# Twelve wider warm-up matmuls, an earlier split of the down weights, and the last output in halves, in a one-core audio tower kernel

## The chip, the cores and the metric

The kernel runs on one core of a Trainium2 chip. The metric is the device time of one execution in microseconds (us); lower is better. The time of a version is the median of its executions.

## The reference

64 clips of 125 frames with 256 features go through three parts. In numpy terms:

```python
pair = concat(x[:, 0:124:2], x[:, 1:124:2], axis=-1)        # 64 x 62 x 512
h = layernorm(tanh(pair @ Wd.T + bd) @ Wp.T + bp) * gamma + beta
h = h + attention(layernorm(h))                             # 16 heads, latent keys and values of width 64
z = layernorm(h)
u = sigmoid(z @ Wu + bu)
for i in 1..4:                                              # expert (s + i - 1) % 4 for position s
    out += where(ceil(4 u) >= i, u / i, 0) * (relu(z @ W1[e] + b1[e]) @ W2[e] + b2[e])
h = h + out                                                 # 64 x 62 x 256
```

`Wd` (512 x 512) are the down weights. The kernel computes all four experts, with 1024 hidden features each, for every position.

## The kernel before

**Tiling.** Two clips of 62 positions make a tile of 124 rows (on the partitions 0 to 61 and 64 to 125), so there are 32 tiles; `resid` holds all of them, 256 columns each. The first stage and the keys and queries work on pairs of tiles (248 columns). A product in float32 is made of three matmuls: both operands are split into a rounded high part and the remainder (`_hi` by ScalarE with a copy, `_lo` by VectorE or GpSimd with a subtraction), and `split_product` (L1096 to L1099) adds hi*hi, hi*lo and lo*hi.

**Stages.** The steps `s` from 0 to 39 are a software pipeline written out by hand: each engine has a function `step(s)` that lists its own instructions in the order in which they run, and the engines meet only in counting semaphores. In step `s` there are parts of the first stage (`hidden`, the 512 x 512 product and its tanh; `front_end`, the projection, one tile at a time), the attention of tile `s-4` and its neighbours, and first units of the experts. After the last step comes the rest of the experts: units of 128 hidden features for a chunk of four tiles (496 columns). `first_layer(i)` is 6 matmuls of 496 columns, ScalarE and VectorE make `fh_hi` and `fh_lo` of the result, and `second_layer(i)` is 12 matmuls of 256 columns, three for each of the four tiles. They alternate, with the first layer three units ahead.

**The start.** SyncE issues all loads in one queue, in the order of the code (L385 to L413); the load of the third input pair, `load_x(2)` (L407), waits until the four `hidden` products of the first pair are done. TensorE begins with 36 matmuls of 128 columns on a tile of ones (L1374 to L1376, `WARM`), and then `hidden(0)`. That waits for the low parts of the first down weights (`wd_lo_ok`) and of the first input (`x0_lo_ok`). `hidden(gi)` of the first pair uses two banks in turn and so also waits for the tanh of product `gi-2` (`h_ok`, L1105). Ahead of its first step ScalarE splits the inputs and the down weights in this order (L811 to L817):

```python
split_x0(0); split_wd(0); split_x0(1); split_wd(1)
split_x(1)
split_wd(2); split_wd(3)
```

(the calls stand one to a line in the code). Then its step 0 has `hidden(0)`, `hidden(1)`, `split_wp` (L618: the projection weights and biases), `hidden(2)` and `hidden(3)`, each a tanh (L645) and a rounded copy (L648). A tanh waits for the low part of product `gi-2` (`hT_lo_ok`, L644). VectorE makes the low parts of the down weights (L837) and of the projection weights (L843). GpSimd has `split_x(1)` (L501) first, then `hidden_lo(0)` (L514), seven memsets, and `hidden_lo(1)`, (2), (3). The first `front_end` (L1123) waits for all four low parts.

**The end.** The last two units are numbers `end-2` and `end-1`. After the second layer of the last unit, VectorE adds four tiles to `resid` (`add_output`, L881), and SyncE stores them when all four are added (`store`, L454 to L461). Each of the 8 chunks is stored by four DMAs: for each clip of a tile the rows 0 to 47 and the rows 48 to 61, with four tiles each. A row of one tile is 1 KB and is not next to another tile's in DRAM. The kernel ends when all stores have landed (L484).

Of the kernel before, what the change touches and what calls it, by code (L numbers as in the profile page):

```python
# [11 lines left out]
P = 128  # L12
CLIPS, FRAMES, D = 64, 125, 256
S = FRAMES // 2
HALF = 64
TILES = CLIPS // 2
# [8 lines left out]
CHUNKS, TPC = 8, TILES // 8  # L25
# [11 lines left out]
DENSE = Y_END + 4  # L37
LAST_STEP = TILES + 7
EARLY = 6
WARM = 36  # L40
SPARSE = FAST + 2


# [1 line left out]
SEQ = [(0, True, p) for p in range(_ahead)]  # L45
# [5 lines left out]
UNITS = [(n, f) for n, (_, pair, _) in enumerate(SEQ) for f in range(KT // 2 if pair else KT)]  # L51
FIRST_UNIT = [UNITS.index((n, 0)) for n in range(len(SEQ))] + [len(UNITS)]
TILES_OF = [2 if pair else TPC for _, pair, _ in SEQ]
TILES_BY = [sum(TILES_OF[:n]) for n in range(len(SEQ) + 1)]
CHUNK_UNIT = FIRST_UNIT[PAIR_SEQ]
DENSE_UNIT = 2 * (DENSE - 8) + 1
LINEAR = DENSE_UNIT + 4 * (LAST_STEP - DENSE) + 3
# [15 lines left out]
def turned_groups(s):  # L73

    if s < FAST:
        return [KF * s + i for i in range(4)]
    g = KF * FAST + 2 * (s - FAST)
    return [g, None, None, g + 1] if g < GROUPS else [None] * 4
# [23 lines left out]

def y_bank(t):
    return 3 if t >= 2 * FAST else 7 if t in (1, 3, 5) else 1 if t == 2 * FAST - 1 else 0


def at_bank(n):
# [18 lines left out]
def build(nc, xT, wdT, bdT, wpT, bp, gamma, beta, wq_in, wkT, wvT, wo_in, wdown_in, wupk_in, wupv_in,  # L126
          w12, b1T_in, b2, wu, bu, c_ident, c_decay, c_headmask, c_gate, out):
    ctx = ExitStack()
    with ctx:
        def sem(name):  # L130
            return ctx.enter_context(nc.semaphore(name))

        def sb(name, shape, dt=F32, stack=None):
            return (stack or ctx).enter_context(nc.sbuf_tensor(name, shape, dt))
# [4 lines left out]
        resid = sb("resid", [P, TILES, D])  # L139
# [16 lines left out]
        psum = ctx.enter_context(nc.psum_tensor("psum", [P, 8, 512], F32))  # L156
# [44 lines left out]
        ones = sb("ones", [P, P], F32R, pa)  # L201
# [95 lines left out]
        g_exp, g_step, w_ok = sem("g_exp"), sem("g_step"), sem("w_ok")  # L297
        f1_sum, f_ok, f_hi_ok, f_lo_ok, f2_sum = (sem(s) for s in ("f1_sum", "f_ok", "f_hi_ok", "f_lo_ok", "f2_sum"))
        y_added, b2_added, stored = sem("y_added"), sem("b2_added"), sem("stored")

        def after(eng, s, count):
            if count > 0:
# [5 lines left out]
        def tile_rows(t):  # L308
            return resid[:, t, :]
# [57 lines left out]
        def ps_e(n):  # L367
            if SEQ[n][1]:
                return psum[:, 1, :].rearrange("p (j d) -> p j d", j=2)
            b = 1 if (n - PAIR_SEQ) % 2 else 3  # L370
            return psum[:, b:b + 2, :].rearrange("p b (j d) -> p (b j) d", j=2)
# [8 lines left out]
        def _(sp):  # L380
# [73 lines left out]
            def store(n):  # L454
                sp.wait_ge(y_added, TILES_BY[n + 1])
                c = SEQ[n][2]
                o = out.rearrange("(c j h) t d -> c h t j d", j=TPC, h=2)[c]
                r = resid[:, TPC * c:TPC * (c + 1), :]
                for half in range(2):
                    for a, b in ((0, 48), (48, S)):  # L460
                        sp.dma_start(o[half, a:b], r[HALF * half + a:HALF * half + b, :, :]).then_inc(stored, 16)  # L461
# [18 lines left out]

            for n in range(PAIR_SEQ, len(SEQ)):
                chunk(n)
            store(len(SEQ) - 1)
            sp.wait_ge(stored, 16 * 4 * CHUNKS)  # L484

        @block.gpsimd
# [113 lines left out]
        def _(act):  # L600
            def split_wd(g):
                act.wait_ge(ld_wd[g], 16)
                nc.scalar.activation(wdT_hi[:, g, :, :].rearrange("p k c -> p (k c)"), wd_raw[:, g, :], ACT.Copy).then_inc(wd_hi_ok, 1)

            def split_x(p):
                if p is None:
                    return
                raw, hi, lo = x_cols(p)
                act.wait_ge(x_in[p % 2], 16 * ((p + 1) // 2))
                after(act, h_sum, KF * (p - 1))  # L610
                nc.scalar.activation(hi, raw, ACT.Copy).then_inc(x_hi_ok, 1)
# [200 lines left out]
            split_wd(0)  # L812
            split_x0(1)
            split_wd(1)
            split_x(1)
            split_wd(2)
            split_wd(3)  # L817
            for s in range(LAST_STEP + 1):
                step(s)

            for i in range(LINEAR + 1, len(UNITS)):
                ffn_hidden(i)
                n, e, pair, c, f = unit(i)
# [10 lines left out]
        def _(dve):  # L834
# [37 lines left out]

            def add_output(n):
                e, t0 = SEQ[n][0], first_tile(n)
                dve.wait_ge(f2_sum, FIRST_UNIT[n + 1])
                if n < PAIR_SEQ:
                    dve.wait_ge(w_ok, t0 // 2 + 1)
                after(dve, b2_added, bias_count(n))
                for j in range(TILES_OF[n]):
                    t = t0 + j  # L880
                    nc.vector.scalar_tensor_tensor(out=tile_rows(t), in0=ps_e(n)[:, j, :], scalar=w_gate[:, e, t:t + 1], in1=tile_rows(t),  # L881
                                                   op0=ALU.mult, op1=ALU.add).then_inc(y_added, 1)

# [199 lines left out]
            for i in range(LINEAR + 1, len(UNITS)):  # L1083
                n, e, pair, c, f = unit(i)
# [10 lines left out]
        def _(pe):  # L1095
# [44 lines left out]
            def first_layer(i):  # L1140
                if i is None:
                    return
                n, e, pair, c, f = unit(i)
                after(pe, f_lo_ok, f_before(i) + 1)
                if i == 0:
                    pe.wait_ge(y_cent, 2 * FAST - 1)
                    pe.wait_ge(h1_ok, FAST - 5)
                if f == 0:
                    if not pair:
                        pe.wait_ge(x2_back[(n - PAIR_SEQ) % 2], 32 * ((n - PAIR_SEQ) // 2 + 1))  # L1150
                    elif e:
                        pe.wait_ge(x2_pair_back[c % 2], 32 * (c // 2 + 1))
                    else:
                        pe.wait_ge(x2_lo_ok, 2 * (c + 1))
                    if n == 0:
                        pe.wait_ge(we0_lo_ok, PARTS // 2)
                    elif e:
                        pe.wait_ge(we_lo_ok, PARTS * (e - 1) + PARTS // 2)
                w_hi = we_hi[e % 2][:, 0:WCOLS].rearrange("p (k f) -> p k f", k=KD)
                w_lo = we_lo[e % 2][:, 0:WCOLS].rearrange("p (k f) -> p k f", k=KD)  # L1160
                hi, lo = x2_of(n)
                for g in range(2 if pair else 1):
                    ft = 2 * f + g if pair else f
                    dst = ps_f(i)[:, PC * g:PC * (g + 1)] if pair else ps_f(i)
                    for k in range(KD):
                        last = split_product(dst, w_hi[:, k, ft * P:(ft + 1) * P], w_lo[:, k, ft * P:(ft + 1) * P],
                                             hi[:, k, :], lo[:, k, :], k == 0, k == KD - 1)
                last.then_inc(f1_sum, 1)

            def second_layer(i):  # L1170
                if i is None or i < 0:
                    return
                n, e, pair, c, f = unit(i)
                pe.wait_ge(f_lo_ok, i + 1)
                if i == 0:
                    pe.wait_ge(y_cent, 2 * FAST)
                    pe.wait_ge(h1_ok, FAST - 4)
                if f == 0:
                    after(pe, y_added, TILES_BY[n - 1 if n > PAIR_SEQ + 1 else min(n, PAIR_SEQ)])
                    if n == 0:  # L1180
                        pe.wait_ge(we0_lo_ok, PARTS)
                    elif e:
                        pe.wait_ge(we_lo_ok, PARTS * e)
                w_hi = we_hi[e % 2][:, WCOLS:].rearrange("p (k d) -> p k d", k=KT)
                w_lo = we_lo[e % 2][:, WCOLS:].rearrange("p (k d) -> p k d", k=KT)
                for g in range(2 if pair else 1):
                    ft = 2 * f + g if pair else f
                    for j in range(TILES_OF[n]):
                        b = (2 * g + j) * 2 if pair else 2 * j
                        hi = fh_hi[:, i % SLOTS, b:b + 2, :].rearrange("p b t -> p (b t)")  # L1190
                        lo = fh_lo[:, i % SLOTS, b:b + 2, :].rearrange("p b t -> p (b t)")
                        last = split_product(ps_e(n)[:, j, :], hi, lo, w_hi[:, ft, :], w_lo[:, ft, :],
                                             ft == 0 and j % 2 == 0, ft == KT - 1 and j % 2 == 1)
                last.then_inc(f2_sum, 1)

            def project(n5):
                if not tile_in(n5):
# [175 lines left out]

            pe.wait_ge(zeroed, 6)  # L1374
            for _ in range(WARM):
                nc.tensor.matmul(psum[:, 7, 0:P], ones[:, :], ones[:, :], start=True, stop=True)  # L1376
            for s in range(LAST_STEP + 1):
                step(s)
            first_layer(LINEAR + 1)
            first_layer(LINEAR + 2)  # L1380
            for i in range(LINEAR, len(UNITS)):
                second_layer(i)
                if i + 3 < len(UNITS):
                    first_layer(i + 3)


_INS = ['x', 'L0_tok_Wd', 'L0_tok_bd', 'L0_tok_Wp', 'L0_tok_bp', 'L0_tok_gamma', 'L0_tok_beta', 'L0_attn_Wq',
# [53 lines left out]
```

## Time and profile before

| | us |
|---|---|
| median of 3 executions | 1093.29 (1090.81 to 1094.43) |
| the profiled execution, its own time | 1093.37 |
| its span in the trace | 1091.5 |
| TensorE busy | 1052.7 (96% of the span) |
| VectorE, ScalarE, GpSimd busy | 644.2, 607.2, 288.4 |
| DMA | 29518 packets, 58.58 MB, 54 GB/s over the span |
| mean granted TensorE clock | 0.99 |

The span is the stretch that the trace covers; times in the rows count from its start. The profiled execution's own time is 1.87 us longer than its span. A busy TensorE in these views means that a matmul was in flight; how fast it worked shows in the distance of one matmul from the next. In views by stretch, "DMA share" is the mean busy share of the core's 16 DMA engines, from the time that packets took; packets can overlap, so it can pass 1.

### The profile page before, as it was taken

What the parts mean: (1) busy time and instruction counts of PE and PEld (TensorE: products, weight loads), DVE (VectorE), ACT (ScalarE), POOL (GpSimd) and SP (SyncE); (2) the same over time, 40 slices, a digit from 0 to 9 for tenths busy, and PEclk for the clock granted to TensorE, in tenths of its full rate; (3) what the DMA queues carried; (4) which work ended last, traced back from release to release, by engine and by line L of the source; (5) the groups of instructions that cost most, each with busy time, mean ns of one, the idle gap of its engine ahead of it and who ended that gap; (6) DMA issues with size and microseconds to landing.
All of it is one profiled execution on the core that took longest, in us unless ns stands there. A gap on an engine that the chain in (4) does not pass through costs nothing.

```text
span 1091.5 us, 23424 instructions
## 1 busy us (share of the span) xinstructions
PE 1052.7 (96%) x9468; PEld 988.1 (91%) x9468; DVE 644.2 (59%) x1313; ACT 607.2 (56%) x1272; POOL 288.4 (26%) x352
## 2 busy tenths in 40 slices
PE   9888899999999998899999999999999999999997
PEld 8888899999999987799999999999999999999997
DVE  4577688877877877777654332245555654344333
ACT  5665677666677656666655445444444444444443
POOL 4676544454555434432220011000000000000000
PEclk9999999999999998999999999999999999999999
DMA  7111001111110013012012111221121111123221
GB/s 222 51 65 57 20 21 39 39 39 39 39 40 1 21 58 116 20 41 96 21 39 76 38 38 41 104 83 38 38 75 39 38 38 38 57 74 96 56 57 38
DMA packets 29518, 58.58 MB, mean 54 GB/s; under 512 B 3426, under 2 KB 19812, under 8 KB 28388
## 3 DMA queue, kind: packets, MB, share of 16 engines
q1 hardware_dynamic: 29412, 57.08, 16.2%
q8 instruction: 76, 1.25, 0.5%
q14 instruction: 30, 0.25, 0.1%
HBM read 44.88 MB, written 12.19 MB: 52 GB/s over the span
## 4 chain that ended last, share of the span: by engine, by line
PE 82%; DVE 8%; POOL 6%; ACT 2%; issue 2%; DVEq 0%; ACTq 0%; POOLq 0%
PE psum L1097 25%; PE psum L1098 24%; PE psum L1099 24%; PE psum L1292 2%; POOL x_lo L501 1%; PE psum L1266 1%; PE psum L1327 1%; DVE fh_lo L870 1%; DVE probs L1005 1%; POOL hT_lo L514 1%; DVE row_max L1000 1%; PE psum L1339 1%; POOL probs L548 1%; PE psum L1376 1%; POOL h_rstd L586 1%
## 5 line engine op out<-in xcount | busy, mean ns | idle before, releaser
L870 DVE TENSOR_TENSOR fh_lo<-psum,fh_hi 128x496 fp32r<-128x496 f32 x256 | 172.3, 673 | 337.6 <-ACT fh_hi L666 336.7
L1097 PE MATMUL psum<-we_hi,fh_hi 128*128 128x256 f32 x1024 | 289.6, 283 | 3.5 <-DVE fh_lo L870 3.4
L1099 PE MATMUL psum<-we_hi,fh_lo 128*128 128x256 f32 x1024 | 288.4, 282 | 0.0
L1098 PE MATMUL psum<-we_lo,fh_hi 128*128 128x256 f32 x1024 | 288.4, 282 | 0.0
L662 ACT ACTIVATE psum<-psum,b1T 128x496 f32<-128x496 f32 x168 | 108.9, 648 | 246.1 <-PE psum L1099 246.1
L1097 PE MATMUL psum<-x_hi,we_hi 128*128 128x248 f32 (+1 forms) x688 | 232.9, 338 | 5.9 <-DVE fh_lo L870 5.9
L1098 PE MATMUL psum<-x_lo,we_hi 128*128 128x248 f32 (+1 forms) x688 | 229.9, 334 | 0.0
L1099 PE MATMUL psum<-x_hi,we_lo 128*128 128x248 f32 (+1 forms) x688 | 229.3, 333 | 0.0
L1097 PEld LDWEIGHTS psum<-we_hi,fh_hi 128*128 128x128 f32 x1024 | 193.9, 189 | 11.9 <-DVE fh_lo L870 4.8
L1098 PEld LDWEIGHTS psum<-we_lo,fh_hi 128*128 128x128 f32 x1024 | 193.6, 189 | 6.0
L1099 PEld LDWEIGHTS psum<-we_hi,fh_lo 128*128 128x128 f32 x1024 | 194.2, 190 | 0.0
L666 ACT ACTIVATE fh_hi<-psum 128x496 fp32r<-128x496 f32 x256 | 150.2, 587 | 8.2
L1097 PEld LDWEIGHTS psum<-x_hi,we_hi 128*128 128x128 f32 x688 | 131.5, 191 | 15.7 <-DVE fh_lo L870 9.0
L1099 PEld LDWEIGHTS psum<-x_hi,we_lo 128*128 128x128 f32 x688 | 131.2, 191 | 13.0
L1098 PEld LDWEIGHTS psum<-x_lo,we_hi 128*128 128x128 f32 x688 | 131.6, 191 | 6.2
L660 ACT ACTIVATE psum<-psum,b1T 128x248 f32<-128x248 f32 x176 | 70.3, 440 | 106.3 <-PE psum L1099 106.1
L526 POOL TENSOR_TENSOR we_lo<-we_raw,we_hi 128x512 fp32r<-128x512 f32 x24 | 31.7, 1321 | 317.0 <-ACT we_hi L676 317.0
L548 POOL TENSOR_TENSOR probs<-probs,decay 128x992 f32<-128x992 f32 x32 | 74.5, 2329 | 44.0 <-DVE probs L975 43.9
L1097 PE MATMUL psum<-x_hi,wdT_hi 128*128 128x248 f32 x256 | 74.4, 291 | 1.2 <-ACT hT L645 1.2
L1098 PE MATMUL psum<-x_lo,wdT_hi 128*128 128x248 f32 x256 | 72.5, 283 | 0.0
L1099 PE MATMUL psum<-x_hi,wdT_lo 128*128 128x248 f32 x256 | 72.2, 282 | 0.0
L514 POOL TENSOR_TENSOR hT_lo<-hT,hT_hi 128x248 fp32r<-128x248 f32 x64 | 45.7, 718 | 72.0 <-ACT hT_hi L648 72.0
(145 smaller groups left out, 1806.5 us busy)
## 6 DMA issues: line engine op xcount, KB each, us to landing
x_hi<-x_spill SPq DMA_DIRECT2D x21, 496.0 KB, 3.6
x_lo<-x_spill SPq DMA_DIRECT2D x21, 496.0 KB, 4.4
x_raw<-in_xT_dram SPq DMA_DIRECT2D x15, 496.0 KB, 3.4
we_raw<-in_w_dram SPq DMA_DIRECT2D x6, 1024.0 KB, 7.3
x_spill<-x_hi SPq DMA_DIRECT2D x16, 248.0 KB, 2.5
x_spill<-x_lo SPq DMA_DIRECT2D x16, 248.0 KB, 2.7
out_dram<-resid SPq DMA_DIRECT2D x16, 192.0 KB
resid<-in_w_dram SPq DMA_DIRECT2D x2, 1024.0 KB, 6.3
```

The lines of the kernel that those rows point to most:

```text
L501: nc.gpsimd.tensor_tensor(lo, raw, hi.bitcast(F32), ALU.subtract).then_inc(x_lo_ok, 1)
L514: nc.gpsimd.tensor_tensor(hT_lo[:, p % 2, g, :, 0:S], hT[:, gi % 2, :].rearrange("p (b t) -> p b t", t=S), hT_hi[:, p % 2, g, :, 0:S].bitc ...
L526: nc.gpsimd.tensor_tensor(we_lo[e % 2][:, part(i)], we_raw[:, part(i)], we_hi[e % 2][:, part(i)].bitcast(F32), ALU.subtract).then_inc(we_l ...
L548: nc.gpsimd.tensor_tensor(probs[:, n4 % 2, :, 0:S], probs[:, n4 % 2, :, 0:S], decay[:, :].unsqueeze(1).broadcast_to([P, HEADS, S]), ALU.mu ...
L660: last = nc.scalar.activation(ps_f(i)[:, PC * g:PC * (g + 1)], ps_f(i)[:, PC * g:PC * (g + 1)], ACT.Relu, bias=b1T[:, col:col + 1])
L662: last = nc.scalar.activation(ps_f(i), ps_f(i), ACT.Relu, bias=b1T[:, col:col + 1])
L666: nc.scalar.activation(fh_hi[:, i % SLOTS, :, 0:S], ps_f_clips(i), ACT.Copy).then_inc(f_hi_ok, 1)
L870: nc.vector.tensor_tensor(fh_lo[:, i % SLOTS, :, 0:S], ps_f_clips(i), fh_hi[:, i % SLOTS, :, 0:S].bitcast(F32), ALU.subtract).then_inc(f_l ...
L1097: nc.tensor.matmul(dst, lhs_hi, rhs_hi, start=first, stop=False)
L1098: nc.tensor.matmul(dst, lhs_hi, rhs_lo, start=False, stop=False)
L1099: return nc.tensor.matmul(dst, lhs_lo, rhs_hi, start=False, stop=last)
L1292: last = nc.tensor.transpose(ps_pT[:, h // 4, (h % 4) * P:(h % 4 + 1) * P], probs[:, n5 % 2, 2 * h:2 * h + 2, :].rearrange("p e k -> p (e ...
```

## The change

It has three parts. `WARM` falls from 36 to 12, and each warm-up matmul streams the ones four times over (512 columns and a whole bank of PSUM, where it was 128). ScalarE splits the down weights 2 and 3 ahead of the second input pair. The last chunk ends in halves: the second layers of the last two units are done for the tiles 0 and 1 of both units, then for the tiles 2 and 3 of both; VectorE adds the first two tiles when the new semaphore `f2_half` says so; and SyncE stores two tiles at a time, by two DMAs of all 62 rows of a clip. The function `light` is added and never called.

```diff
-WARM = 36
+WARM = 12
...
+def light(s):
+    return turned_groups(s)[0] is None and s < DENSE
...
 (SyncE, after the last chunk's loads)
-            store(len(SEQ) - 1)
+            o = out.rearrange("(c j h) t d -> c h t j d", j=TPC, h=2)[CHUNKS - 1]
+            for g in range(2):
+                sp.wait_ge(y_added, TILES_BY[len(SEQ) - 1] + 2 * g + 2)
+                for half in range(2):
+                    t = TILES - TPC + 2 * g
+                    sp.dma_start(o[half, :, 2 * g:2 * g + 2, :], resid[HALF * half:HALF * half + S, t:t + 2, :]).then_inc(stored, 16)
 (ScalarE)
             split_wd(1)
-            split_x(1)
             split_wd(2)
             split_wd(3)
+            split_x(1)
 (VectorE, add_output)
-                dve.wait_ge(f2_sum, FIRST_UNIT[n + 1])
+                if n < len(SEQ) - 1:
+                    dve.wait_ge(f2_sum, FIRST_UNIT[n + 1])
+                else:
+                    dve.wait_ge(f2_half, 2)
...
+                    if n == len(SEQ) - 1 and j == 2:
+                        dve.wait_ge(f2_sum, FIRST_UNIT[n + 1])
 (TensorE)
-            def second_layer(i):
+            def second_layer(i, tiles=None, done=None):
...
-                    for j in range(TILES_OF[n]):
+                    for j in tiles or range(TILES_OF[n]):
...
-                last.then_inc(f2_sum, 1)
+                last.then_inc(done or f2_sum, 1)
...
             for _ in range(WARM):
-                nc.tensor.matmul(psum[:, 7, 0:P], ones[:, :], ones[:, :], start=True, stop=True)
+                nc.tensor.matmul(psum[:, 7, :].rearrange("p (a b) -> p a b", a=4), ones[:, :], ones[:, :].unsqueeze(1).broadcast_to([P, 4, P]),
+                                 start=True, stop=True)
...
-            for i in range(LINEAR, len(UNITS)):
+            end = len(UNITS)
+            for i in range(LINEAR, end - 2):
                 second_layer(i)
-                if i + 3 < len(UNITS):
+                if i + 3 < end:
                     first_layer(i + 3)
+            for tiles, last_done in ((range(2), f2_half), (range(2, TPC), f2_sum)):
+                for i in (end - 2, end - 1):
+                    second_layer(i, tiles, last_done)
```

## Rows read from the trace of the kernel before

**Rows 1.** The page: busy time, share and instructions by engine.

```profile
PE 1052.7 (96%) x9468; PEld 988.1 (91%) x9468; DVE 644.2 (59%) x1313; ACT 607.2 (56%) x1272; POOL 288.4 (26%) x352
```

**Rows 2.** TensorE in order of time: start, duration, instruction, the wait before it.

```profile
1.48 7.94 PE L1376 MATMUL psum<-ones 128*128 128x128 f32 x36 [1.48 <-POOL eps L493]
9.22 0.52 PE L1097 MATMUL psum<-x_hi,wdT_hi 128*128 128x248 f32 x1
```

**Rows 3.** Stretches: length, busy us of PE, PEld, DVE, ACT, POOL, clock, DMA share, GB/s.

```profile
13.00:14.00 1.00, 1.00 (x6) 1.00 (x6) 1.00 (x1) 0.10 (x1) 1.00 (x2) 1.00 1.06 376
15.00:16.00 1.00, 1.00 (x11) 1.00 (x10) 0.27 (x2) 0.98 (x3) 1.00 (x5) 1.00 1.22 247
```

**Rows 4.** VectorE's splits of the down weights, in order of time.

```profile
5.88 0.69 DVE L837 TENSOR_TENSOR wdT_lo<-resid,wdT_hi 128x512 fp32r<-128x512 f32 x1 [1.12 <-ACT wdT_hi L603]
...
8.02 0.69 DVE L837 TENSOR_TENSOR wdT_lo<-resid,wdT_hi 128x512 fp32r<-128x512 f32 x1 [0.36 <-ACT wdT_hi L603]
...
11.73 3.53 DVE L837 TENSOR_TENSOR wdT_lo<-resid,wdT_hi 128x512 fp32r<-128x512 f32 x2 [3.02 <-ACT wdT_hi L603]
```

**Rows 5.** ScalarE in order of time.

```profile
10.15 1.03 ACT L611 ACTIVATE x_hi<-x_raw 128x992 fp32r<-128x992 f32 x1 [2.16 <-DMA x_raw<-in_xT_dram]
11.08 1.13 ACT L603 ACTIVATE wdT_hi<-resid 128x512 fp32r<-128x512 f32 x2
12.19 0.47 ACT L645 ACTIVATE hT<-psum,bd_sb 128x248 f32<-128x248 f32 x1
...
15.34 1.14 ACT L621 ACTIVATE wpT_hi<-resid 128x512 fp32r<-128x512 f32 x2
...
17.24 0.47 ACT L645 ACTIVATE hT<-psum,bd_sb 128x248 f32<-128x248 f32 x1
```

**Rows 6.** GpSimd in order of time.

```profile
11.33 2.31 POOL L501 TENSOR_TENSOR x_lo<-x_raw,x_hi 128x992 fp32r<-128x992 f32 x1 [9.90 <-ACT x_hi L611]
13.59 1.11 POOL L514 TENSOR_TENSOR hT_lo<-hT,hT_hi 128x248 fp32r<-128x248 f32 x1
...
15.91 0.68 POOL L514 TENSOR_TENSOR hT_lo<-hT,hT_hi 128x248 fp32r<-128x248 f32 x1
18.23 1.82 POOL L514 TENSOR_TENSOR hT_lo<-hT,hT_hi 128x248 fp32r<-128x248 f32 x2 [1.65 <-ACT hT_hi L648]
...
24.11 2.32 POOL L501 TENSOR_TENSOR x_lo<-x_raw,x_hi 128x992 fp32r<-128x992 f32 x1 [0.60 <-DVE resid L931]
```

**Rows 7.** The third input pair: SyncE's issue, and ScalarE's split of it.

```profile
17.35 0.33 SPq L383 DMA_DIRECT2D x_raw<-in_xT_dram  x1
```

```profile
21.66 1.03 ACT L611 ACTIVATE x_hi<-x_raw 128x992 fp32r<-128x992 f32 x1 [1.22 <-DMA x_raw<-in_xT_dram]
```

**Rows 8.** The end of the kernel in order of time, all engines.

```profile
1082.27 0.28 PE L1097 MATMUL psum<-we_hi,fh_hi 128*128 128x256 f32 x1
...
1082.35 0.68 DVE L870 TENSOR_TENSOR fh_lo<-psum,fh_hi 128x496 fp32r<-128x496 f32 x1 [2.10 <-ACT fh_hi L666]
...
1084.96 0.28 PE L1099 MATMUL psum<-we_hi,fh_lo 128*128 128x256 f32 x1
1085.28 1.66 DVE L881 SCALAR_TENSOR_TENSOR resid<-psum,w_gate,resid 128x256 f32<-128x256 f32 x4 [2.26 <-PE psum L1099]
1086.96 2.14 SPq L461 DMA_DIRECT2D out_dram<-resid  x4
```

**Rows 9.** DMA from 1087 to 1092 us (5 us): packets, and their share of 16 engines.

```profile
DMA packets 556, 0.51 MB, mean 102 GB/s; under 512 B 60, under 2 KB 556, under 8 KB 556
...
q1 hardware_dynamic: 556, 0.51, 44.7%
```

**Rows 10.** Stretches of the last store, columns as in rows 3.

```profile
1087.75:1088.00 0.25, 0.00 (x0) 0.00 (x0) 0.00 (x0) 0.00 (x0) 0.00 (x0) 1.00 0.55 152
...
1090.50:1090.75 0.25, 0.00 (x0) 0.00 (x0) 0.00 (x0) 0.00 (x0) 0.00 (x0) 0.50 0.19 62
```

**Rows 11.** DMA from 103.5 to 108 us (4.5 us), two spills of `x2`, 128 rows each.

```profile
DMA packets 544, 0.51 MB, mean 113 GB/s; under 512 B 32, under 2 KB 544, under 8 KB 544
...
q1 hardware_dynamic: 544, 0.51, 33.8%
```

More of the change, by code:

```diff
@@ L299, in build @@
         y_added, b2_added, stored = sem("y_added"), sem("b2_added"), sem("stored")
+        f2_half = sem("f2_half")
         def after(eng, s, count):
```

## The prediction

> **What bounds the kernel now.** I read the page first. TensorE is busy for 96% of the span [rows 1], so 1052.7 us of matmuls are neither added nor taken away by this change but for the warm-up, and what it can move is the start, before TensorE has enough to do, and the end, after its last matmul. So I then read both ends in order of time, and the DMA view of the last store.
>
> At the start three engines hand one another the first input pair. TensorE does 36 warm-up matmuls from 1.48 us, and its first real product starts at 9.22 [rows 2], although what it waits for, the low part of the first down weights, is there at 5.88 + 0.69 = 6.57 [rows 4]. Its speed is low: from 13 to 14 us it starts 6 matmuls, from 15 to 16 us 11 [rows 3]. The granted clock's column says 1.00 in both, but the distance of 248-column matmuls, some 0.21 us and then some 0.11, is that of 1.2 and of 2.4 GHz; the faster level came only after 14 us. ScalarE waits for the second input pair until 10.15 and only then splits the down weights 2 and 3 [rows 5]; VectorE takes 3.53 us for their two low parts where it took 0.69 for one, beside GpSimd's 2.31 us [rows 4, 6]. The first tanh starts at 12.19, the third at 17.24, and the last two low parts on GpSimd end at 18.23 + 1.82 = 20.05 [rows 5, 6]. The first projection follows, and the chain goes on through GpSimd at 24.11 [rows 6].
>
> At the end TensorE finishes at 1084.96 + 0.28 = 1085.24, VectorE adds four tiles in 1.66 us, and SyncE issues four DMAs from 1086.96 to 1089.10 [rows 8]. Bytes flow from about 1087.75 to 1090.70 [rows 10], and the span ends 0.8 us after them, at 1091.5.
>
> **The warm-up.** No row has a 512-column matmul at this point. By the 248-column ones at the low level (6 to 7 in 1 us, 0.86 ns a column [rows 3]) one costs 0.44 us and twelve 5.3; at the high level it would be half. So the warm-up ends between 4.1 and 6.8 us and no longer holds `hidden(0)`, which starts at 6.6 to 6.8, some 2.5 us earlier than 9.22 [rows 2]. Before, the level rose 5 us after the wide, dense matmuls began at 9.22. Here wide matmuls begin at 1.48, so I expect the rise by about 8 us.
>
> **The split of the down weights.** ScalarE is idle for 2.16 us ahead of 10.15 [rows 5]; the weights were issued before that input, and I take them as landed by about 9, so their 1.13 us move into idle time. What SyncE issues is unchanged in number and order. The first tanh moves from 12.19 to 11.1, behind `split_x(1)`, which still waits for its DMA until 10.15. The second tanh, which waited for TensorE, runs at about 12.0. Then `split_wp` (1.14 us, and two biases up to 17.24, together 1.9 [rows 5]) runs from 12.9 to 14.8, and the third tanh at 14.8, 2.4 us earlier. Its product is ready: `hidden(2)` waits for the first tanh and ends at 13.0 at the high level. VectorE's low parts then fall before 11.3, when GpSimd is idle, so I take 0.69 for each.
>
> GpSimd is next late. Its `split_x(1)` stays at 11.33 + 2.31 [rows 6]. The first `hidden_lo` took 1.11 us where another took 0.68 [rows 6]; with the short one and the same memsets, low part 1 ends at 16.2 to 16.6. The fourth tanh waits for it, its copy ends at about 17.2, and the last low part at 17.9 to 18.4. The first projection was held until 20.05 and is now held until then: 1.7 to 2.1 us earlier, and I take 1.8. The next queue that could hold it is the third input: SyncE issues it at 17.35, after four products, and ScalarE splits it from 21.66 to 22.69 [rows 7], 1.4 us ahead of GpSimd's use at 24.11. The products end near 14.4 now, so the issue moves earlier with them, behind the same bytes; if it landed no earlier, the gain would still be 1.4. From there to the end no instruction waits for a DMA, so I carry the gain through. Bounds: 0.5 lost (TensorE stays at the low level, products end at 16.7 and the first projection takes 1.3 us longer), 2.2 gained.
>
> **The halves on TensorE and VectorE.** The second layer of `end-2` starts at 1082.27; its half is 6 matmuls, 0.7 us. The half of `end-1` then waits for the low part that ends at 1082.35 + 0.68 = 1083.03 [rows 8]: about 0.1 us of new wait, and first half done at about 1084.0. VectorE adds two tiles by 1084.9 (0.42 each), and SyncE issues the first two DMAs 2.06 us earlier than 1086.96. The second half is added by 1086.3 and issued by 1087.3.
>
> **The store.** This is the term that decides. The last store has 556 packets, 60 of them under 512 B [rows 9]; the spill has 544, 32 of them small [rows 11]. The spill's data are 2 x 256 rows of 992 B, so each of its DMAs adds 16 small packets: one for each DMA engine that it runs on. The store's data are 496 rows of 1 KB, and 60 is 2 x (16 + 14): its DMAs of 48 rows ran on 16 engines, those of 14 rows on 14. Rows are dealt out in equal whole shares, 3 and 1 to an engine. The change makes every DMA 62 rows, and 62 is 2 x 31: if shares must be equal, the most engines up to 16 is two. I take two, and the same two for all four DMAs.
>
> The Trainium skill, page DMA: Bandwidth & Descriptors, section Why a DMA increments its semaphore by 16 and not by 1, says just this: the engine count is the largest number up to 16 that divides the slowest dimension of both sides, and the hardware queues take the lowest-numbered engines. By that rule 62 rows get two engines; the trace agrees for 48 and 14 rows, and has no case of 62.
>
> The price: 496 data packets on two engines are 248 each. A 1 KB packet took 0.338 x 4.5 x 16 / 512 = 47.5 ns of an engine in the spill [rows 11], and 0.447 x 5 x 16 / 496 = 72 ns in the store before [rows 9]. The spill moved 340 GB/s over all 128 partitions, the store some 200 over the 62 of one clip; two engines reach neither total, so I take the shorter, 47.5 ns: 11.8 us. No row has an engine with no neighbours; I allow a sixth less, 40 ns, and 72 ns on the other side: 9.9 to 17.9 us. First bytes come 0.8 us after the first issue (1087.75 after 1086.96), at 1085.7, so the last come at 1097.5 and the span ends 0.8 later, at 1098.3: 6.8 us later than 1091.5. With the ends 4.9 and 12.9.
>
> **The sum.** -1.8 at the start, +6.8 at the end: +5.0. The profiled execution took 1093.37 (the median of the runs shown is 1093.29, so it is a typical one): 1098.4 us.
>
> **The rivals.** First, the side that isn't slower: the 62 rows are dealt unevenly over all 16 engines. Then the second pair of DMAs (issued at 1086.3 and 1086.8, 248 packets at 72 ns on 16 engines, 1.1 us from 1087.1) is through at 1088.2, the span ends at 1089.0, 2.5 earlier, and with the start 4.3 are gained: 1089.1. For it: 48 and 14 rows don't show what happens to a number that has no divisor near 16. Against: 14 rows got exactly 14 engines. It decides from about 5 engines on, where 496 x 0.0475 / 5 = 4.7 us of transfer make the tail as long as before. Chance 0.15.
>
> Second, two engines, but nothing gained at the start: the low level of TensorE's clock lasts, since TensorE now has pauses (between its second and third product it waits some 1.5 us for the tanh) where it had none up to 17 us. Then the first projection is about 0.5 us later than computed for before, and the time is 1093.4 + 6.8 + 0.5 = 1100.7. Each product of 12 matmuls costs 1.2 us more for as long as it lasts. Against: the wide matmuls run unbroken from 1.48 to about 8. Chance 0.1.
>
> Third, two engines at 72 ns a packet, because one clip's partitions, not the number of engines, set that time: +12.9 - 1.8, 1104.5. The row of the store speaks for it, the spill against. Chance 0.1. The rest, 0.65, is the forecast; its own range, by 40 to 60 ns a packet and 1 to 2.2 us at the start, is 1096 to 1102.
>
> **The numbers.** About 0.3% (3.3 us) is what a measurement of this kernel can tell from no change. The forecast's median lies 1.7 us beyond that, and a packet of 41 ns would put it inside; with the three readings before spread over 3.6 us, some 2 in 10 of the forecast's cases count as the same. Slower 0.70, same 0.17, faster 0.13. The range 1094.5 to 1104.5 leaves out the uneven deal and the far end.
>
> **What would show it.** In the changed profile: `hidden(0)` at 6.6 to 6.8 us; 11 matmuls in 1 us by 8 to 9; the down weights' four low parts at 0.69 each before 11; the first projection at about 18.2 and GpSimd's next `x_lo` at about 22.3. At the end: the first store issued at about 1083.1 (1084.9 less 1.8); 8 small packets in the last store, not 60; a DMA share near 0.125 for about 12 us. The prediction is wrong at its main step if the small packets are 60 or more and the last bytes come within 2 us of the last issue; wrong at its size if the share is 0.125 but for 10 or 18 us; wrong at the start if the first projection stays at 20.

## The result and the profile after

The changed kernel takes 1097.49 us (median of 7 executions, 1096.79 to 1099.62), the kernel before 1093.29 (7 executions, 1090.81 to 1094.43). The ratio is 1.0049 (95% interval 1.0037 to 1.0060): 4 to 6.6 us slower. The profiled execution took 1099.33 us, with a span of 1097.5.

The page after, first lines: busy time by engine, and the page's DMA count.

```profile
PE 1046.1 (95%) x9444; PEld 978.4 (89%) x9444; DVE 643.2 (59%) x1313; ACT 607.7 (55%) x1272; POOL 288.4 (26%) x352
...
DMA packets 29465, 58.56 MB, mean 53 GB/s; under 512 B 3374, under 2 KB 19760, under 8 KB 28336
```

TensorE has 24 matmuls fewer than before [rows 1], as the warm-up says, and the page counts 52 small packets (under 512 B) fewer than the 3426 on the page of before. The larger packets are the same in number but for one (26092 and 26091), so the 52 are the small packets of DMA engines that no longer take part: 60 less 8.

**The end.** In order of time, all engines, start and duration first:

```profile
1082.19 0.38 PE L1113 MATMUL psum<-we_hi,fh_hi 128*128 128x256 f32 x1
...
1083.20 0.88 DVE L897 SCALAR_TENSOR_TENSOR resid<-psum,w_gate,resid 128x256 f32<-128x256 f32 x2 [1.06 <-PE psum L1115]
...
1084.10 5.14 SPq L494 DMA_DIRECT2D out_dram<-resid  x4
...
1084.29 0.28 PE L1115 MATMUL psum<-we_hi,fh_lo 128*128 128x256 f32 x1
1084.60 0.88 DVE L897 SCALAR_TENSOR_TENSOR resid<-psum,w_gate,resid 128x256 f32<-128x256 f32 x2 [0.53 <-PE psum L1115]
```

The DMA view from 1082 to 1098 us (16 us):

```profile
DMA packets 504, 0.51 MB, mean 32 GB/s; under 512 B 8, under 2 KB 504, under 8 KB 504
...
q1 hardware_dynamic: 504, 0.51, 9.7%
```

And three stretches of it: length, busy us of PE, PEld, DVE, ACT, POOL, granted clock, DMA share, GB/s:

```profile
1085.50:1086.00 0.50, 0.00 (x0) 0.00 (x0) 0.00 (x0) 0.00 (x0) 0.00 (x0) 1.00 0.08 18
...
1092.00:1092.50 0.50, 0.00 (x0) 0.00 (x0) 0.00 (x0) 0.00 (x0) 0.00 (x0) 0.50 0.13 47
...
1096.50:1097.00 0.50, 0.00 (x0) 0.00 (x0) 0.00 (x0) 0.00 (x0) 0.00 (x0) 0.50 0.05 16
```

The first store is issued at 1084.10, ahead of TensorE's end at 1084.57, where before the store began 1.7 us after that end [rows 8]. The halves work. But the last store has 8 small packets where it had 60 [rows 9], two for each of the four DMAs, and a DMA share of 0.13, two engines of 16 (2/16 = 0.125). Bytes flow until 1096.7, and the span ends 12.93 us after TensorE's last matmul. Before it was 1091.5 - 1085.24 = 6.26 [rows 8]. That is 6.67 us lost.

**The start.** TensorE, then ScalarE, VectorE and GpSimd, in order of time:

```profile
1.48 4.89 PE L1392 MATMUL psum<-ones 128*128 128x512 f32 x12 [1.48 <-POOL eps L504]
6.46 0.38 PE L1113 MATMUL psum<-x_hi,wdT_hi 128*128 128x248 f32 x1
...
15.41 0.38 PE L1113 MATMUL psum<-x_hi,wdT_hi 128*128 128x248 f32 x1 [0.73 <-ACT hT L656]
...
18.85 0.39 PE L1151 MATMUL psum<-bias,ones 128*128 128x256 f32 x1 [1.78 <-POOL hT_lo L525]
```

```profile
8.06 2.17 DVE L848 TENSOR_TENSOR wdT_lo<-resid,wdT_hi 128x512 fp32r<-128x512 f32 x3 [0.43 <-ACT wdT_hi L614]
13.39 1.96 DVE L854 TENSOR_TENSOR wpT_lo<-resid,wpT_hi 128x512 fp32r<-128x512 f32 x2 [3.15 <-ACT wpT_hi L632]
...
15.82 0.69 DVE L861 TENSOR_TENSOR resid<-resid 128x512 f32<-128x512 f32 x1
```

```profile
13.67 1.13 POOL L525 TENSOR_TENSOR hT_lo<-hT,hT_hi 128x248 fp32r<-128x248 f32 x1
...
16.00 1.67 POOL L525 TENSOR_TENSOR hT_lo<-hT,hT_hi 128x248 fp32r<-128x248 f32 x2
18.13 1.47 POOL L525 TENSOR_TENSOR hT_lo<-hT,hT_hi 128x248 fp32r<-128x248 f32 x2 [0.46 <-ACT hT_hi L659]
...
23.91 2.33 POOL L512 TENSOR_TENSOR x_lo<-x_raw,x_hi 128x992 fp32r<-128x992 f32 x1 [0.60 <-DVE resid L947]
```

TensorE by stretches, columns as above:

```profile
13.00:14.00 1.00, 1.00 (x11) 1.00 (x10) 0.61 (x1) 1.00 (x3) 1.00 (x2) 1.00 1.05 384
...
17.00:18.00 1.00, 0.07 (x1) 0.00 (x0) 0.00 (x0) 0.83 (x3) 0.67 (x2) 1.00 1.01 320
18.00:19.00 1.00, 0.15 (x1) 0.15 (x2) 0.00 (x0) 0.82 (x3) 0.74 (x2) 1.00 0.91 373
...
20.00:21.00 1.00, 1.00 (x7) 1.00 (x6) 0.00 (x0) 0.00 (x0) 0.00 (x0) 0.50 0.83 203
```

The first product starts at 6.46 and runs at the high level of 2.4 GHz (its matmuls are 0.11 to 0.12 us apart), and the first projection at 18.85, 1.26 us earlier than 20.11. But TensorE had stood idle for 1.78 us ahead of it, the granted clock fell to 0.5 (1.2 GHz) at about 19.2, and the 13 matmuls took until 21.7. GpSimd's next `x_lo` starts at 23.91, where it started at 24.11 [rows 6]. Of 1.26 us, 0.20 are left. TensorE's last matmul ends 0.67 us earlier than before; the other 0.47 lie in the middle of the kernel, where the two traces meet the low level at different places (last section).

### The profile page after: what moved, and what is told of

It is laid out like the page before. It is cut to its first block, busy times and chain, and to the rows that moved or that the text cites. A ratio compares the mean times of both kernels' runs of the same rounds, so it can differ in the third digit from the quotient of the medians.

```text
span 1097.5 us, 23376 instructions
## 1 busy us (share of the span) xinstructions
PE 1046.1 (95%) x9444; PEld 978.4 (89%) x9444; DVE 643.2 (59%) x1313; ACT 607.7 (55%) x1272; POOL 288.4 (26%) x352
## 4 chain that ended last, share of the span: by engine, by line
PE 80%; DVE 8%; POOL 6%; ACT 2%; issue 2%; DMA 1%; SPq 0%; DVEq 0%; ACTq 0%; POOLq 0%
PE psum L1113 25%; PE psum L1114 24%; PE psum L1115 24%; PE psum L1308 2%; POOL x_lo L512 1%; PE psum L1282 1%; PE psum L1343 1%; DVE probs L1021 1%; POOL hT_lo L525 1%; DVE fh_lo L881 1%; DVE row_max L1016 1%; PE psum L1355 1%; POOL probs L559 1%; POOL h_rstd L597 1%; PE psum L1243 1%
```

## Experiments on the last store

The first four ask why the store takes so long. All keep the same 496 data packets; where the number of DMAs changes, the kernel's last wait counts them all (not shown here).

**e1_rows48.** The changed kernel, rows cut as the kernel before cuts them.

```diff
-                    sp.dma_start(o[half, :, 2 * g:2 * g + 2, :], resid[HALF * half:HALF * half + S, t:t + 2, :]).then_inc(stored, 16)
+                    for a, b in ((0, 48), (48, 62)):
+                        sp.dma_start(o[half, a:b, 2 * g:2 * g + 2, :], resid[HALF * half + a:HALF * half + b, t:t + 2, :]).then_inc(stored, 16)
```

> The changed kernel, with its last store cut by rows as before: eight DMAs, of 48 and of 14 rows, two tiles each. Theory A (a store runs on as many engines as the largest divisor of its rows up to 16): 4 x (16 + 14) = 120 small packets in the last store, bytes at some 200 GB/s; the store is then bound by its eight issues of about 0.53 us from 1084.1, the last bytes come near 1089.2, the span ends about 5.4 us after TensorE where it ended 12.9 after: 7.5 us faster than the changed kernel, some 1091.5, that is 1 to 2 us faster than before. Theory B (it is the halving itself, small stores of two tiles, that costs): at most 1 or 2 us of the 12.9 come back, and the time stays above 1096.

**e2_rows60.** The same with `((0, 60), (60, 62))`.

> The same with cuts of 60 and 2 rows. Theory A: 60 has the divisor 15, so 4 x (15 + 2) = 68 small packets and the time of the cut by 48 and 14 within 0.7 us. Theory C (only multiples of 16 are spread, everything else above 16 rows goes to two engines): 4 x (2 + 2) = 16 small packets, a share near 0.125, and the time of the changed kernel, 1097 to 1098.

**e3_rows31.** The same with `((0, 31), (31, 62))`.

> The same with cuts of 31 and 31 rows. Theory A: 31 is prime, so one engine, the same for all eight DMAs: 8 small packets, a share near 0.0625, 496 packets at the 41.7 ns that they took at 49 GB/s on two engines are 20.7 us, the span ends near 1106, some 9 us after the changed kernel. Theory C: two engines, as the changed kernel. If rows were dealt unevenly over 16: as the cut by 48 and 14.

**e4_whole.** The kernel before, with only its last store changed:

```diff
-            store(len(SEQ) - 1)
+            sp.wait_ge(y_added, TILES_BY[len(SEQ)])
+            o = out.rearrange("(c j h) t d -> c h t j d", j=TPC, h=2)[CHUNKS - 1]
+            for half in range(2):
+                sp.dma_start(o[half], resid[HALF * half:HALF * half + S, TILES - TPC:TILES, :]).then_inc(stored, 16)
```

> The kernel before, with nothing but its last store changed: two DMAs of 62 rows with all four tiles, after all four adds. Theory A: two engines, 4 small packets, bytes from 1087.75 for 12 us, the span ends near 1100.5: 1102, 9 us slower than before. Theory B (the halving costs, not the rows): two issues fewer, as before or 1 us faster.

The kernel before had a median of 1092.06 us beside these (20 executions).

| kernel | cuts of rows | median us (executions) | ratio to before, 95% | small packets | TensorE's end to span's end |
|---|---|---|---|---|---|
| e1_rows48 | 48, 14 | 1089.96 (11) | 0.9984 (0.9976 to 0.9993) | 120 | 4.57 |
| e2_rows60 | 60, 2 | 1088.98 (9) | 0.9973 (0.9961 to 0.9985) | 68 | 3.86 |
| e3_rows31 | 31, 31 | 1108.63 (1) | none, one execution | 8 | 23.45 |
| e4_whole | 62, four tiles | 1101.85 (4) | 1.0097 (1.0080 to 1.0114) | 4 | 15.49 |

The packets and their share of 16 engines, for e1_rows48 (1084 to 1090 us):

```profile
DMA packets 616, 0.51 MB, mean 85 GB/s; under 512 B 120, under 2 KB 616, under 8 KB 616
...
q1 hardware_dynamic: 616, 0.51, 31.6%
```

for e2_rows60 (1084 to 1090; the first bytes are earlier):

```profile
DMA packets 565, 0.52 MB, mean 86 GB/s; under 512 B 68, under 2 KB 564, under 8 KB 564
```

for e4_whole (1084 to 1099):

```profile
DMA packets 500, 0.51 MB, mean 34 GB/s; under 512 B 4, under 2 KB 500, under 8 KB 500
```

and for e3_rows31 (1084 to 1107), with SyncE's issues:

```profile
DMA packets 499, 0.50 MB, mean 22 GB/s; under 512 B 8, under 2 KB 499, under 8 KB 499
...
q1 hardware_dynamic: 499, 0.50, 6.4%
```

```profile
1082.87 15.71 SPq L495 DMA_DIRECT2D out_dram<-resid  x8
```

Theory A holds in every case, by a count and not by a time alone: 4 x (16 + 14) = 120, 4 x (15 + 2) = 68, 8 x 1 = 8, 2 x 2 = 4. The Trainium skill's page DMA: Bandwidth & Descriptors, section Why a DMA increments its semaphore by 16 and not by 1, gives the rule: the number of engines is the largest one up to 16 that divides the slowest dimension of both sides. The six row counts here, 62, 48, 14, 60, 31 and 2, agree with it. Theory C falls with 60 rows, which aren't a multiple of 16 and ran on 15 engines. Theory B falls twice: halves with cut rows are faster than the kernel before, and whole rows without halves cost 9.8 us. e3_rows31 and the changed kernel have the same count of small packets, and the one has twice as many DMAs; its share of 6.4% is one engine of 16, the other's 13% two. From 1088 to 1104 us the one engine moved 24 GB/s; in the changed kernel the two moved 48 from 1089 to 1096.

e1_rows48's span ends 4.57 us after TensorE, 8.4 less than the changed kernel's 12.93, where 7.5 less was expected. e2_rows60 has the lowest median, 3.1 us under the kernel before and 1.0 under e1_rows48; the intervals of the two ratios overlap, so which of the two cuts is better stays open.

## Experiments on the start, and on what is left of the end

**f3_both** is the kernel before with the two changes at the start alone, **f1_warm** and **f2_order** with one of them each. The warm-up, in f3_both and f1_warm:

```diff
-WARM = 36
+WARM = 12
-                nc.tensor.matmul(psum[:, 7, 0:P], ones[:, :], ones[:, :], start=True, stop=True)
+                nc.tensor.matmul(psum[:, 7, :].rearrange("p (a b) -> p a b", a=4), ones[:, :], ones[:, :].unsqueeze(1).broadcast_to([P, 4, P]),
+                                 start=True, stop=True)
```

The order, in f3_both and f2_order:

```diff
-            split_x(1)
             split_wd(2)
             split_wd(3)
+            split_x(1)
```

> The kernel before with the two changes at the start alone (the warm-up and the earlier split of the down weights), its end untouched. Theory P (the prediction): the first projection starts 1.7 us earlier and this is carried to the end, 1.7 us faster, ratio 0.9984. Theory Q (GpSimd's low parts wait beside VectorE, and the first projection then meets the low clock or the late third input): only what reaches GpSimd's next x_lo counts, 0.2 to 0.9 us, ratio 0.9992 to 0.9998, not to be told from no change.

> The kernel before with the twelve wide warm-up matmuls alone. hidden(0) starts near 6.6 and at the high level, but the down weights 2 and 3 still come behind the second input: VectorE ends them near 15.3, beside GpSimd, and the first projection stays between 19.2 and 20.1, where it was. No change within 0.5 us by either theory; if the clock alone bounded the start, 1 us faster or more.

> The kernel before with the earlier split of the down weights alone. TensorE starts at 9.2 and at the low level, its second product ends near 14.3 and holds the second tanh as before; the low parts 2 and 3 take 0.69 each. Theory P and Q: 0 to 0.5 us, since each of the two changes needs the other.

**t1_tail60** is e2_rows60 with both start changes undone.

> The kernel before with the halves at the end alone, cut by 60 and 2 rows, its start untouched. The span ended 6.26 us after TensorE's last matmul before and 3.9 us after it with this end: theory A says 2.4 us faster (ratio 0.9978) whatever the start does. If the 3.1 us of the kernel with both were mainly the start's, this one would gain 1.5 us or less.

The kernel before had a median of 1092.42 us beside these (33 executions).

| kernel | median us (executions) | ratio to before, 95% |
|---|---|---|
| f3_both | 1092.00 (11) | 0.9995 (0.9987 to 1.0004) |
| f1_warm | 1092.73 (10) | 1.0005 (0.9996 to 1.0014) |
| f2_order | 1092.43 (10) | 1.0000 (0.9991 to 1.0009) |
| t1_tail60 | 1090.51 (11) | 0.9984 (0.9976 to 0.9993) |

At the start nothing measurable is gained: theory Q. The predicted 0.9984 lies outside f3_both's interval. At the end t1_tail60 gains 0.8 to 2.6 us, with 2.4 expected. f1_warm has the longest pause. TensorE in order of time:

```profile
14.41 0.54 PE L1097 MATMUL psum<-x_hi,wdT_hi 128*128 128x248 f32 x1 [3.73 <-DVE wdT_lo L837]
...
21.62 0.38 PE L1135 MATMUL psum<-bias,ones 128*128 128x256 f32 x1 [0.31 <-POOL hT_lo L514]
```

Its third product waits 3.73 us for the low part that VectorE still makes beside GpSimd, runs at the low level from 14.4 to 20, and the first projection comes at 21.62, 1.5 us later than in the kernel before, where 19.2 to 20.1 was expected. f2_order alone keeps TensorE unbroken up to 16.6 us and at the low level up to 13.3, and its first projection comes at 19.70.

**g1_fill, g2_actq, g3_all** start from e2_rows60. g1_fill adds `warm(7)` (seven matmuls of 512 columns on the ones, as the warm-up's) after `hidden(turned[0], 0)` in step 1. g2_actq leaves the pieces of 60 rows to SyncE and gives those of 2 rows to ScalarE:

```diff
...
+            for g in range(2):
+                act.wait_ge(y_added, TILES_BY[len(SEQ) - 1] + 2 * g + 2)
+                for half in range(2):
+                    t = TILES - TPC + 2 * g
+                    nc.scalar.dma_start(o[half, 60:62, 2 * g:2 * g + 2, :], resid[HALF * half + 60:HALF * half + 62, t:t + 2, :]).then_inc(stored, 16)
```

g3_all has both, and issues `load_x(2)` ahead of the first load of `we_raw0`.

> The changed kernel with the cut by 60 and 2 rows (1088.98 before) and seven more matmuls of 512 columns on the ones in step 1, between hidden(4) and the wait of the first projection, where TensorE stood idle for 1.8 us and the granted clock then fell to 0.5. Theory K (the fall cost the start its gain): the clock stays at 1.00 from 17 to 24 us, the first projection takes 1.8 us again and GpSimd's x_lo of the third input comes at 22.9, held by that input's DMA (landed at 21.9, split until 22.9), 0.6 to 1.0 us earlier: about 1088.2. Theory L (the third input's landing is the bound by itself): the clock stays up and the x_lo stays at 23.5, nothing gained.

> The changed kernel with the cut by 60 and 2 rows, the pieces of 2 rows issued by ScalarE, which is idle there, and those of 60 by SyncE. If the end is bound by SyncE's issues, the last issue comes about 1 us earlier and the span ends 2.9 to 3.4 us after TensorE, where it was 3.9: 1088.2. If it is bound by the bytes (496 packets on 15 engines at some 200 GB/s), nothing changes.

> Both of these together, and SyncE issues the third input pair ahead of the 1 MB of expert weights that stood before it. Theory K: that input lands before 20 us, no longer holds anything, and the x_lo comes at about 22.5, 1.0 to 1.4 us earlier than 23.5; with the issue by ScalarE 1.5 to 2.4 us under 1088.98, 1086.6 to 1087.5. Theory L: the same. If neither start edit reaches the end, only the 0.5 to 1.0 us of the issue remain.

Beside a median before of 1092.83 us (22 executions): g1_fill 1089.61 (7 executions, ratio 0.9972, 0.9960 to 0.9985), g2_actq 1089.22 (9, 0.9970, 0.9960 to 0.9981), g3_all 1089.67 (12, 0.9976, 0.9966 to 0.9986). None can be told from e2_rows60's 0.9973. In g2_actq both engines issued at once,

```profile
1084.49 2.24 SPq L494 DMA_DIRECT2D out_dram<-resid  x4
1084.50 2.22 ACTq L848 DMA_DIRECT2D out_dram<-resid  x4
```

and the span still ended 4.53 us after TensorE: the issues weren't the bound there. In g1_fill the clock did stay up, one stretch of TensorE alone (length, busy, clock, DMA share, GB/s):

```profile
19.00:20.00 1.00, 0.85 (x4) 1.00 0.99 391
```

What the start does in each trace, in us from the span's start (GpSimd's x_lo is that of the third input pair):

| kernel | start changes | split of the second input | first projection | its statistics | x_lo | x_lo less the split |
|---|---|---|---|---|---|---|
| before | none | 10.15 | 20.11 | 21.96 | 24.11 | 13.96 |
| e4_whole | none | 10.31 | 19.24 | 21.09 | 23.24 | 12.93 |
| t1_tail60 | none | 10.75 | 19.69 | 21.55 | 23.70 | 12.95 |
| f2_order | order | 10.38 | 19.70 | 21.55 | 23.71 | 13.33 |
| f1_warm | warm-up | 10.26 | 21.62 | 23.47 | 25.62 | 15.36 |
| the changed kernel | both | 10.21 | 18.85 | 21.75 | 23.91 | 13.70 |
| f3_both | both | 10.13 | 18.75 | 21.36 | 23.51 | 13.38 |
| e1_rows48 | both | 10.40 | 19.04 | 21.34 | 23.49 | 13.09 |
| g2_actq | both | 10.39 | 19.03 | 21.58 | 23.73 | 13.34 |
| e3_rows31 | both | 10.41 | 19.05 | 22.22 | 24.37 | 13.96 |
| e2_rows60 | both | 10.92 | 19.56 | 21.41 | 23.56 | 12.64 |
| g1_fill | both, filled | 11.20 | 19.84 | 21.69 | 23.85 | 12.65 |
| g3_all | both, filled, load moved | 11.36 | 20.25 | 22.00 | 24.15 | 12.79 |

With both changes the first projection comes 8.64 us after the split of the second input, to 0.02 us in seven of the eight traces (8.89 in g3_all). With neither it is 9.96 in one trace and 8.93 and 8.94 in two: the high level came at 11.4 us in e4_whole and at 12.6 in t1_tail60, and not after 14. From the projection to its statistics it is 1.85 us at the high level (1.75 in g3_all), and 2.3 to 3.2 in the five where the clock fell. So at equal clock the start gains some 0.3 us (12.94 less 12.64), and up to 1.3 where the high level of the kernel without the changes comes late. Where the clock falls, `x_lo` comes 13.09 to 13.96 us after the split, 0.15 to 1.0 later than 12.94, and the gain is gone. From the statistics to `x_lo` it is 2.15 us in every row, also in g1_fill: the third input, split from 21.91 there, never held it. That half of theory K falls, and so does the gain that it promised g3_all: the third input's split starts at 21.38 there and not before 20, and `x_lo` comes at 24.15, where 22.5 was expected. The first half of theory K, that the low clock costs 0.45 to 1.3 us, is what the rows show, but g1_fill's time doesn't rise out of the noise, and e2_rows60 shows the same 12.64 without filling, where the clock didn't fall after the same pause. Whether filling pays on average stays open.

What the start gains or loses is handed on at first: the `x_lo` of a later pair, at 92.94 us in the kernel before, starts 68.8 to 69.1 us after this one in all thirteen traces. Past that the low level in the middle blurs it. f1_warm's 1.5 us are gone by 388 us (the same VectorE instruction starts at 388.73 and 388.81), in a trace without the low stretch near 119 us that the kernel before has.

## Why the prediction was right

**The store**, its deciding step, held in mechanism and size. Two engines: 8 small packets, share 0.13. The time: bytes for 11.9 us (1084.8 to 1096.7), predicted 11.8, and 6.67 us lost at the end, predicted 6.8 with the new wait of TensorE in it. Two errors cancel in it. A packet took 43 ns of an engine at the steady 48 GB/s (1.024 KB over 24 GB/s), not 47.5, which makes 10.6 us for 248 on each; and in the first 3 us of the store it was not at that rate, 18 GB/s at 1085.5. SyncE's issues also grew, four in 5.14 us where they took 2.14, and one of them alone took 3.46. They fall in the same first 3 us, and no run shows whether they are why the two engines weren't yet at their rate. In e4_whole the same mechanism cost 9.8 us where 9 was expected.

**The halves** came as worked out: TensorE pauses 0.1 us at 1082.19, VectorE's first two adds take 0.88 us, the first issue at 1084.10 is 2.2 us ahead of where it stood relative to TensorE's end (1.7 us after; now 0.5 before). The rival of the even spread, 4.3 us gained, was wrong about 62 rows, but e2_rows60 is what it described: 3.1 us under before, with 2.4 at the end in the traces.

**The start** failed as a term: -1.8 was predicted, -0.5 (-1.4 to +0.4) measured by f3_both, and 0.20 in the profiled pair. The chain up to GpSimd was right: `hidden(0)` at 6.46, four low parts by 10.2, third tanh at 14.89. Two steps in it were not. First, I took the short 0.68 us for GpSimd's first low part; it took 1.13, beside VectorE's split of the projection weights at 13.39 to 15.35, and the second was stretched in the same way beside VectorE's addition at 15.82 (1.05 against 0.66 free). The splits of the down weights moved out of the contention and other pairs moved in: 0.9 us, and the projection came at 18.85, not 17.9 to 18.4. The Trainium skill, page SBUF — State Buffer, section Who interferes with whom, says that a VectorE instruction with two inputs in SBUF contends with a GpSimd instruction that reads SBUF, over a port that the two share. The pairs above agree that the two slow each other. Second, I carried the gain through the projection at the high level, and named pauses only as a rival for the products before it. The pause that I had left out is the one ahead of the projection itself, 1.78 us where it had been 0.70. After it the clock fell in five of the six traces with both changes and no filling, and in neither of the two with filling. The rival put the first projection 0.5 us late. In the changed kernel it came 1.26 early and `x_lo` 0.20 early, but counted from the second input's split `x_lo` is 0.8 later than in the two traces with an unchanged start and an early rise (13.70 against 12.94). What happened was a fall after a pause, not a rise that never came.

The sum was +5.0; the profiled pair gives 1099.33 - 1093.37 = +5.96, the ratio +5.4 and the medians +4.2. That the sum came so close is in part luck: by the traces the store's term was right at +6.7, and with the start at -0.5 in place of -1.8 it would have said +6.2.

## What to carry to other kernels

Count the rows of every store: in all the stores here their largest divisor up to 16 was the number of DMA engines, and the small packets of a DMA view show it. 62 rows want 60 and 2, or 48 and 14, not one piece. A wait that a change shortens on one engine can open a pause on TensorE, and here a pause of 1.8 us ahead of a chain was followed by matmuls at half their speed in five traces of six; when work is moved out of a contention between VectorE and GpSimd, look at what now runs in its place.

## What was not expected of the hardware

The two warm-ups left TensorE at different levels. After 36 matmuls of 128 columns, back to back for 7.7 us, the products still ran at 1.2 GHz for 2.2 to 5 us more (four traces: the kernel before, e4_whole, t1_tail60, f2_order; by the distance of the matmuls, since the column of the granted clock reads 1.00 there). After twelve of 512 columns the first product at 6.46 ran at 2.4 GHz. The twelve took 4.89 us; at the low level alone they would have taken 5.3, an estimate from 0.86 ns a column.

And the low level comes back in the middle of the kernel. In thirteen traces of near relatives the granted clock was low for 10 to 24 us in all, in three to six places: near 119, 426 and 457 us in most, near 32, 86 and 396 in some. Before such a place TensorE has a pause, but the pause doesn't settle it: after 2.33 us of idleness at 86 us the clock fell in the kernel before, and after 2.34 at the same place it didn't in the changed kernel. What decides between the two stays open. TensorE's last matmul ended between 1082.4 and 1085.4 us in these traces, and this hides any gain under 1 us in a single profile.
